# A double layer norm whose second factor comes from the first variance, with the router's product inside its loop

### What is the reference?

```python
def _layernorm(x, axis=-1, eps=1e-05):
    m = jnp.mean(x, axis=axis, keepdims=True)
    v = jnp.var(x, axis=axis, keepdims=True)
    return (x - m) / jnp.sqrt(v + eps)
...
        residual = hidden_states
        x = _layernorm(hidden_states, ln_gamma, ln_beta)   # here with gamma, beta and rsqrt(var + 1e-05)
        tokens = x.reshape(-1, D)
        logits = tokens @ router_w                         # 192 x 8
        probs = jax.nn.softmax(logits, axis=-1)
        topw, topi = jax.lax.top_k(probs, TOP_K)
...
        return residual + out.reshape(Bz, Sz, D)
...
    h = h + _L1_ffn_ref(_layernorm(h, axis=-1), ...)
```

### What does the change do?

`twice_norm` takes the place of `turned_norm` for this norm. The second variance is worked out from the first on GpSimd: with r = (v + eps)^-0.5 the variance of the normalised row is v r r, and the second factor is (v r r + eps)^-0.5; the mean of the normalised row is taken as zero. ScalarE multiplies the rows by the second factor. The router's product is in the same loop, with the tokens on the partitions (the turned rows are the weights, the router's eight columns move), and VectorE copies the scores of an older group at the end of each turn. `route` loses its product and its transposes and starts from `scores`. The loop over the groups is written out.

```diff
+            @block.vector
...
+                def statistics(g):
+                    half = g % 2
+                    if g >= 2:
+                        dve.wait_ge(pool_steps, (g - 1) * 4)
+                    for k in range(TT):
+                        dve.bn_stats(stats[:, half, k, :], H[:, g * TT + k, :]).then_inc(normed, 1)
+                    dve.wait_ge(normed, g * 2 * TT + TT)
+                    for k in range(TT):
+                        dve.bn_aggr(mean_var[:, half, k, :], stats[:, half, k, :]).then_inc(normed, 1)
+                    dve.wait_ge(normed, g * 2 * TT + 2 * TT)
+                    dve.tensor_scalar(var[:, half, :], mean_var[:, half, :, 1], EPS, None, ALU.add).then_inc(var_done, 1)
+
+                def normalise(g):
+                    half = g % 2
+                    dve.wait_ge(rstd_done, g + 1)
+                    if g >= 2:
+                        dve.wait_ge(rows_done, (g - 1) * TT)
+                    for k in range(TT):
+                        dve.tensor_scalar(once[:, half, k, :], H[:, g * TT + k, :], mean_var[:, half, k, 0:1], rstd[:, half, k:k + 1],
+                                          ALU.subtract, ALU.mult).then_inc(once_done, 1)
+                    dve.wait_ge(once_done, (g + 1) * TT)
+                    dst = H[:, g * TT:g * TT + TT, :]
+                    dve.tensor_tensor(dst, dst, once[:, half, :, :], ALU.add).then_inc(added, 1)
+
+                def take(g):
+                    dve.wait_ge(scored, g + 1)
+                    dve.tensor_copy(scores[:, g * TT:g * TT + TT, :], product[:, g % 2, 0:TT * E].rearrange("p (t e) -> p t e", e=E)).then_inc(taken, 1)
+
+                statistics(0)
+                for g in range(GROUPS):
+                    if g + 1 < GROUPS:
+                        statistics(g + 1)
+                    normalise(g)
+                    if g >= 2:
+                        take(g - 2)
+                for g in range(GROUPS - 2, GROUPS):
+                    take(g)
...
+            @block.gpsimd
...
+                for g in range(GROUPS):
+                    half, n = g % 2, g * 4
+                    pool.wait_ge(var_done, g + 1)
+                    if g >= 2:
+                        pool.wait_ge(rows_done, (g - 1) * TT)
+                    pool.tensor_tensor(rstd[:, half, :], var[:, half, :], power[:, :], ALU.pow).then_inc(rstd_done, 1)
+                    pool.wait_ge(rstd_done, g + 1)
+                    pool.tensor_tensor(square[:, :], mean_var[:, half, :, 1], rstd[:, half, :], ALU.mult).then_inc(pool_steps, 1)
+                    pool.wait_ge(pool_steps, n + 1)
+                    pool.tensor_tensor(square[:, :], square[:, :], rstd[:, half, :], ALU.mult).then_inc(pool_steps, 1)
+                    pool.wait_ge(pool_steps, n + 2)
+                    pool.tensor_scalar(square[:, :], square[:, :], EPS, None, ALU.add).then_inc(pool_steps, 1)
+                    pool.wait_ge(pool_steps, n + 3)
+                    pool.tensor_tensor(rstd2[:, half, :], square[:, :], power[:, :], ALU.pow).then_inc(pool_steps, 1)
+                    pool.wait_ge(pool_steps, n + 4)
...
+            @block.tensor
...
+                def turn(g):
+                    half = g % 2
+                    pe.wait_ge(rows_done, (g + 1) * TT)
+                    if g >= 2:
+                        pe.wait_ge(copied, (g - 1) * 2)
+                    for c in range(2):
+                        for k in range(TT):
+                            last = pe.transpose(turned[:, half, c, P * k:P * k + P], rows[:, half, k, C2 * c:C2 * c + C2], idn[:, :])
+                    last.then_inc(turned_done, 1)
+
+                def score(g):
+                    half = g % 2
+                    pe.wait_ge(copied, g * 2 + 2)
+                    if g >= 2:
+                        pe.wait_ge(taken, g - 1)
+                    for k in range(TT):
+                        for c in range(2):
+                            last = pe.matmul(product[:, half, E * k:E * k + E], xT[:, half, c, P * k:P * k + P], router[:, c, :],
+                                             start=(c == 0), stop=(c == 1))
+                    last.then_inc(scored, 1)
+
+                turn(0)
+                for g in range(GROUPS):
+                    if g + 1 < GROUPS:
+                        turn(g + 1)
+                    score(g)
...
+            @block.scalar
...
+                def scale_rows(g):
+                    half = g % 2
+                    act.wait_ge(once_done, (g + 1) * TT)
+                    act.wait_ge(pool_steps, (g + 1) * 4)
+                    if g >= 2:
+                        act.wait_ge(turned_done, g - 1)
+                        act.wait_ge(stored[half], 16 * (g // 2))
+                    for k in range(TT):
+                        act.activation(rows[:, half, k, :], once[:, half, k, :], ACT.Copy, scale=rstd2[:, half, k:k + 1]).then_inc(rows_done, 1)
+
+                def copy_turned(g):
+                    act.wait_ge(turned_done, g + 1)
+                    if g >= 2:
+                        act.wait_ge(scored, g - 1)
+                    for c in range(2):
+                        act.activation(xT[:, g % 2, c, :], turned[:, g % 2, c, :], ACT.Identity, bias=gamma_beta[:, c, 1:2],
+                                       scale=gamma_beta[:, c, 0:1]).then_inc(copied, 1)
+
+                scale_rows(0)
+                for g in range(GROUPS):
+                    if g + 1 < GROUPS:
+                        scale_rows(g + 1)
+                    copy_turned(g)
...
-            turned_norm(nc, "moe_norm", H, idn, xT, twice=True, gamma_beta=gamma_beta, store_to=x_rows)
-            route(nc, xT, router, idn, const["routing"], gates, tokens, results, group_expert, E)
+            twice_norm(nc, H, idn, router, scores, gamma_beta, x_rows)
+            route(nc, scores, idn, const["routing"], gates, tokens, results, group_expert, E)
...
-                step(dve.tensor_reduce(high[:, :], probs[:, :, :], AX.X, ALU.max))
-                dve.tensor_tensor(left[:, :, :], probs[:, :, :], wide(high), ALU.subtract).then_inc(exp_ready, 1)
+                step(dve.tensor_reduce(high[:, :], scores[:, :, :], AX.X, ALU.max))
+                dve.tensor_tensor(left[:, :, :], scores[:, :, :], wide(high), ALU.subtract).then_inc(exp_ready, 1)
```

More of the change, by code:

```diff
@@ L1106, in _, with twice_norm @@
                         sp.wait_ge(stored[half], 16 * (GROUPS // 2))
+def twice_norm(nc, H, idn, router, scores, gamma_beta, store_to):
+    with ExitStack() as part:
+        pt = Store(nc, part, "moe_norm")
+        stats = pt.sb("stats", [P, 2, TT, 6])
+        mean_var = pt.sb("mean_var", [P, 2, TT, 2])
+        var = pt.sb("var", [P, 2, TT])
+        power = pt.sb("power", [P, TT])
+        rstd = pt.sb("rstd", [P, 2, TT])
+        square = pt.sb("square", [P, TT])
+        rstd2 = pt.sb("rstd2", [P, 2, TT])
+        once = pt.sb("once", [P, 2, TT, D])
+        rows = pt.sb("rows", [P, 2, TT, D])
+        xT = pt.sb("xT", [C2, 2, 2, SEQ])
+        turned = pt.ps("turned", [C2, 2, 2, SEQ])
+        product = pt.ps("product", [P, 2, SEQ])
+        scored, taken = pt.sem("scored"), pt.sem("taken")
+        E = scores.shape[2]
+        normed, var_done, rstd_done, pool_steps = pt.sem("normed"), pt.sem("var_done"), pt.sem("rstd_done"), pt.sem("pool_steps")
+        power_set, once_done, rows_done = pt.sem("power_set"), pt.sem("once_done"), pt.sem("rows_done")
+        turned_done, copied, added = pt.sem("turned_done"), pt.sem("copied"), pt.sem("added")
+        stored = [pt.sem("stored_even"), pt.sem("stored_odd")]
+        with nc.Block() as block:
+            @block.vector
+            def _(dve):
+                def statistics(g):
[33 more added lines that the diff above has]
+            @block.gpsimd
+            def _(pool):
+                pool.memset(power[:, :], -0.5).then_inc(power_set, 1)
+                pool.wait_ge(power_set, 1)
+                for g in range(GROUPS):
[14 more added lines that the diff above has]
+            @block.tensor
+            def _(pe):
+                def turn(g):
[23 more added lines that the diff above has]
+            @block.scalar
+            def _(act):
+                def scale_rows(g):
[19 more added lines that the diff above has]
+                    copy_turned(g)
+            @block.sync
+            def _(sp):
+                for g in range(GROUPS):
+                    half = g % 2
+                    sp.wait_ge(rows_done, (g + 1) * TT)
+                    sp.dma_start(store_to[g * SEQ:g * SEQ + SEQ, :].rearrange("(k p) d -> p k d", p=P), rows[:, half, :, :]).then_inc(stored[half], 16)
+                for half in range(2):
+                    sp.wait_ge(stored[half], 16 * (GROUPS // 2))
@@ L2435, in experts_stage @@
             pt = Store(nc, part, "moe")
-            xT = pt.sb("xT", [C2, 2, TOKENS])
+            scores = pt.sb("scores", [P, TILES, E])
             router = pt.sb("router", [C2, 2, E])
```

(9 more changed lines are left out.)

### Where does the old version spend its time?

One profiled execution on the slowest core, in us unless ns is written; L12 is line 12 of the kernel. 1 busy time (PEld: TensorE's weight loads), 2 busy tenths in 40 slices (PEclk: granted clock), 3 DMA queues, 4 the chain that ended last, 5 costly groups with the idle time before them and its releaser, 6 DMA issues. The chain is left out here.

```text
span 4887.2 us, 75424 instructions
## 1 busy us (share of the span) xinstructions
PE 4069.6 (83%) x21066; PEld 2084.3 (43%) x21066; DVE 2877.0 (59%) x5216; ACT 2142.8 (44%) x4504; POOL 1086.9 (22%) x1330
## 2 busy tenths in 40 slices
PE   4669999996699999876888879799999547999992
PEld 3323333342223333342366646444444325777772
DVE  3978888747888888445244423177777766111114
ACT  2536666624366666442266612166565320222220
POOL 6730000005500000011022200022222211444440
PEclk8879999998799999995599989899999868999996
DMA  6642222203622222000011110154444111555556
GB/s 86 181 123 78 77 78 78 61 0 113 179 62 78 78 78 78 9 5 2 2 26 26 26 36 0 29 103 83 86 83 83 35 42 53 171 168 168 167 168 189
DMA packets 464504, 389.55 MB, mean 80 GB/s; under 512 B 67454, under 2 KB 420913, under 8 KB 464369
## 3 DMA queue, kind: packets, MB, share of 16 engines
q1 hardware_dynamic: 439024, 346.98, 26.8%
q0 software_dynamic: 16896, 34.63, 3.2%
q10 hardware_dynamic: 8448, 6.29, 0.4%
HBM read 282.70 MB, written 103.83 MB: 79 GB/s over the span
## 5 line engine op out<-in xcount | busy, mean ns | idle before, releaser
L798 DVE TENSOR_REDUCE att_neg_max<-att_s_ps 128x1 f32<-128x512 f32 x1536 | 994.8, 685 | 197.6 <-PE att_s_ps L612 190.5
L740 ACT ACTIVATE att_probs<-att_st_ps 128x1024 f32<-128x1024 f32 x768 | 749.8, 1016 | 406.6 <-PE att_st_ps L675 406.5
L612 PE MATMUL att_s_ps<-main_H 96*128 96x512 bf16 x1536 | 556.3, 395 | 100.7 <-DVE att_neg_max L798 62.4
L675 PE MATMUL att_st_ps<-main_H 99*128 99x512 bf16 x1536 | 460.4, 382 | 13.3 <-issue 6.5
L656 PE MATMUL att_o_ps<-att_probs,att_v_sb 128*32 128x512 f32 x3072 | 410.8, 607 | 1.4 <-ACT att_probs L740 1.4
L612 PEld LDWEIGHTS att_s_ps<-main_H 96*128 96x128 bf16 x1536 | 132.9, 97 | 614.0 <-DVE att_neg_max L798 509.8
L2599 PE MATMUL slots_out_ps<-slots_w,slots_hid 128*128 128x192 f32 x1728 | 292.7, 326 | 0.0
L2658 DVE TENSOR_SCALAR slots_xT<-slots_turned_ps,slots_affine 128x256 f32<-128x256 f32 x144 | 71.7, 539 | 374.9 <-PE slots_turned_ps L2572 374.9
L773 POOL CAST att_max_parts<-att_neg_max 128x16 bf16<-128x16 f32 x96 | 18.8, 196 | 1216.2 <-DVE att_neg_max L798 1216.2
L2599 PEld LDWEIGHTS slots_out_ps<-slots_w,slots_hid 128*128 128x128 f32 x1728 | 279.1, 190 | 0.3 <-issue 0.3
L915 PE MATMUL dense_out_ps<-dense_staged,tok_wf 128*128 128x512 f32 x576 | 251.4, 599 | 16.0 <-ACT dense_staged L902 16.0
(11 more groups left out here) (319 smaller groups left out, 7173.4 us busy)
## 6 DMA issues: line engine op xcount, KB each, us to landing
slots_w<-in_L_ffn_w_dram SPq DMA_DIRECT2D x72, 576.0 KB, 4.2
main_H<-q_parts SPq DMA_DIRECT2D x576, 64.0 KB, 2.2
main_H<-k_parts SPq DMA_DIRECT2D x576, 64.0 KB, 2.2
sets_v_rep<-v_rows SPq DMA_DIRECT2D x256, 128.0 KB, 4.9
slots_w<-in_L_ffn_w_dram SPq DMA_DIRECT2D x72, 384.0 KB, 4.1
v_rows<-proj_v_sb SPq DMA_DIRECT2D x96, 256.0 KB, 3.2
att_v_sb<-v_rows SPq DMA_DIRECT2D x96, 256.0 KB, 2.8
q_parts<-main_H SPq DMA_DIRECT2D x96, 192.0 KB, 2.3
```

What stands on the lines that cost most here:

```text
L612: pe.matmul(s_ps[:, m % 2, :], q_sb[0:96, s, h, P * q:P * q + P], k_sb[0:96, s, h, :], start=True, stop=True).then_inc(s_done, 1)
L675: last = pe.matmul(st_ps[:, h, :], k_sb[0:ROWS, s, h, P * t:P * t + P], q_sb[0:ROWS, s, h, :], start=True, stop=True)
L740: act.activation(probs[:, t % 2, 2 * half:2 * half + 2, :], st_ps[:, 2 * half:2 * half + 2, :], ACT.Exp, scale=SCALE).then_inc(exp_done, 1)
L798: dve.tensor_reduce(neg_max[:, s % 2, h, q:q + 1], s_ps[:, m % 2, :], AX.X, ALU.max, negate=True).then_inc(s_read, 1)
```

### How long did it take before?

| | us |
|---|---|
| median of 3 runs (lowest to highest) | 4899.47 (4895.44 to 4900.32) |
| profiled execution, time / span | 4889.2 / 4887.2 |
| PE busy | 4069.6 (83%) |
| VectorE (DVE) busy | 2877.0 (59%) |
| ScalarE (ACT) busy | 2142.8 (44%) |
| GpSimd (POOL) busy | 1086.9 (22%) |
| mean of one power of 128x4 on GpSimd in this norm | 1.04 |
| mean of one residual add of a group (128x768) on VectorE in this norm | 0.96 |

### What did the forecast say?

The prediction took VectorE to bound the merged loop: 1.8 + 16 x 4.4 + 7 = 79 us, plus about 2 us for routing constants, 81 against 151.5 us. Saving 70 us gave 4829 us, between 4815 and 4845.

### What happened to the run time?

Run time went down by 1.3%.

| us | before | after |
|---|---|---|
| median of 4 runs (lowest to highest) | 4898.49 (4895.44 to 4900.32) | 4830.65 (4827.57 to 4832.13) |
| ratio, 95% interval | | 0.9865 (0.985 to 0.9879) |
| profiled execution, time / span | 4889.2 / 4887.2 | 4832.1 / 4830.3 |
| first statistics of the norm to the router's softmax | 4016.75 - 3865.23 = 151.5 | 3960.13 - 3871.12 = 89.0 |
| softmax to the end of the span | 4887.2 - 4016.75 = 870.5 | 4830.3 - 3960.13 = 870.2 |

What follows compares the result with a forecast made beforehand.

Steps and rivals of the forecast that it cites:

- both parts: Norm statistics to last copy of the router's logits, 151.5 us: first VectorE sets the pace, then TensorE, with nothing overlapping.
- VectorE's remaining work: New norm loop, per group: statistics 1.78, rows 1.23, add 0.96, copy of scores about 0.19 us, together 4.2 us.
- fits below VectorE: New norm loop, per group: ScalarE 3.3, TensorE 3.6 and GpSimd about 3 us all stay under VectorE's 4.2 us.
- TensorE's eight products a group: New norm loop: eight short router products added to TensorE's 1.94 us of turning, estimated at about 1.7 us.
- 4.4 us a group: New norm loop: time taken per group, VectorE's 4.2 us plus possible waiting for ScalarE and TensorE in a row.
- the tail: End of the new norm loop: scale, turn, copy, score and take after the 16 groups, 7 us.
- 2 us that VectorE was to wait for the routing constants: After the new loop: about 2 us come back because the constants no longer load behind the router loop.
- The sum of filling, 16 groups and tail: Whole new norm loop: 1.8 + 16 x 4.4 + 7 = 79 us.
- 70 us: Saving forecast for the stretch from the norm's first statistics to the last logits copy: 151.5 - 81 us.
- The way to a slower kernel: New norm loop: two buffers let no two groups overlap, 14 us each, 225 us in all, about 4973 us; slower 0.03.

### Why was the prediction right, and where a step of it was not?

The forecast was 4829 us, between 4815 and 4845; measured were 4830.65 us. The main cause is that two loops that lay one behind the other became one shorter loop: the norm loop, limited by VectorE, lost its second statistics and its second normalisation, and the router's product, until then a loop of its own limited by TensorE, moved into it. From the first statistics to the softmax the stretch fell from 151.5 to 89.0 us, and what follows took 870.5 and 870.2 us.

- Right: both parts lay one behind the other on the path. With only the norm made cheaper the stretch fell by 46.6 us (kernel 4847.13 us); with only the router's product taken into the loop it fell by 34.9 us (4858.8 us). Each half is a gain of its own.
- Right: VectorE's remaining work. I summed 4.2 us a group with the copy of the scores; in the kernel with the cheaper norm alone, which has no such copy (0.19 us), a group took 3.82 us with VectorE busy for 19.42 of 20 us.
- Wrong: that the work of every other engine "fits below VectorE". It held for ScalarE and GpSimd (17.02 and 20.91 of 30 us busy), not for TensorE. The term that failed is TensorE's eight products a group, put at 1.7 us. They took 3.42 us, because an f32 product is two records and a transpose one: 256 records for 128 product calls, 128 for 128 transposes. One record takes 3.42 / 16 = 0.21 us, so 1.7 us is the price of eight records and not of eight products. With 1.92 us of turning, TensorE sets 4.99 us a group at the granted clock of 0.50, with 30.00 of 30 us busy. With half of the products left out the stretch fell from 89.0 to 71.7 us, which shows it. The trace of the kernel before already had the sign: its router loop has 32 calls, two for each of 16 groups, and 64 records, which the prediction took for 64 products. The Trainium skill, page "FP8 and Floating Point Precision", section "TensorE Precision Notes", says that a true FP32 product takes four passes. The trace agrees only that it takes more than one: it shows two records a call, and the price here goes by these.
- Wrong in size: 4.4 us a group. I added 0.2 us to VectorE's 4.2 us because its copy of an older group's scores may wait for ScalarE and TensorE in a row. The wait is there, 0.98 us a group, but it comes from TensorE's load and not from the order of the waits, and a group takes 4.99 us. With half of the products left out a group took 4.08 us.
- Undersized: the tail (scale, turn, copy, score, take). I put 7 us; from the end of the last normalisation (3946.34 + 1.24 us) to the last copy's end at 3959.81 it was 12.2 us, since two groups of products at 3.42 us and one more turn were still to do on a full TensorE.
- Oversized: 2 us that VectorE was to wait for the routing constants, whose load no longer hides behind the router loop. It waited 0.33 us for them.

The sum of filling, 16 groups and tail was 79 us, and it measured 88.7 to the end of the last copy. The measured parts follow TensorE: 11.8 us from the first statistics to its first product, 14 groups of 4.99 us, two groups of products of 3.42 us without a turn between them, and the copy.

```profile
3882.93 3.42 PE L1214 MATMUL moe_norm_product<-moe_router,moe_norm_xT 96*128 96x8 f32 x16
...
3952.74 6.83 PE L1214 MATMUL moe_norm_product<-moe_router,moe_norm_xT 96*128 96x8 f32 x32
```

So the stretch saved 62.5 and not 70 us. By the stretch alone the time would be 4836 us, still inside the range. That it came out within 2 us of the forecast is luck: the medians differ by 67.8 us, 5 us more than the stretch. That difference lies inside the interval of 59 to 73 us and is not located; against the seven later executions of the kernel before, with a median of 4895.59 us, 64.9 us are saved.

The way to a slower kernel, a ring of waits that lets no two groups overlap (14 us a group), did not come: groups follow each other every 4.99 us.

Multiplying the rows on ScalarE brings little in the changed kernel: with the multiplication put back on VectorE the stretch grew by 2.4 us only, in one run. What it is worth in a loop that VectorE limits, as with the cheaper norm alone, was not measured.

### What carries over to other kernels?

When two stages with different limits are merged into one loop, add up the work per turn on each engine, and price each instruction from a record of its own kind: a product and a transpose of the same tile are not the same price here (3.42 and 1.92 us for eight). Compare the calls in the source with the records in the trace: here one f32 product leaves two. The halves of such a change need not add up (46.6 + 34.9 against 62.5 us here), and the shortfall is about the number of turns times the distance between the new limit and the old one (16 x 1.17 us here). Look for the engine without gaps in a window of the loop before more work is moved off the engine that was the limit before.

### What did the runs show of the hardware that was not expected?

TensorE's granted clock stayed at 0.50, the level of 1.2 GHz, through the whole new loop, although its records fill 30.00 of 30 us; it had stood idle for 10.6 us before its first turn of the stage, and before that, from 3860 to 3871 us, the clock was 1.00. In the router's loop of before, with 20.00 of 20 us busy, the clock was 1.00. Whether the new loop would be shorter at the higher clock is not shown: no run had it.

A multiplication of 128x4 on GpSimd took 0.20 us at the start of the stage and 0.93 us in the steady loop:

```profile
3874.12 0.20 POOL L1186 TENSOR_TENSOR moe_norm_square<-moe_norm_mean_var,moe_norm_rstd 128x4 f32<-128x4 f32 x1
...
3924.35 0.96 DVE L1159 TENSOR_TENSOR main_H<-main_H,moe_norm_once 128x768 f32<-128x768 f32 x1
...
3924.43 0.93 POOL L1186 TENSOR_TENSOR moe_norm_square<-moe_norm_mean_var,moe_norm_rstd 128x4 f32<-128x4 f32 x1
```

In the loop it begins 0.08 us after the start of VectorE's add of two SBUF operands and ends 0.05 us after its end; with the norm alone, the first power of a group began 0.1 us after the start of such an add and took 1.73 us, against 1.01 us at the start of the stage. The Trainium skill, page "SBUF — State Buffer", section "SBUF: two separate sides", says that a VectorE operation with two SBUF inputs and a GpSimd operation that reads SBUF exclude each other for the whole instruction. The trace agrees: the additional 0.73 and 0.72 us are most of the 0.96 us of the add. No run took the add away. In the changed loop this sets no pace, as TensorE has no gap there.
